# A transformer layer on one core: the turns' PSUM bank and the three banks of the maxima's scores become one round of four

**Profiler page.** The page is one execution under the profiler, slowest core; times in us unless marked ns, Lnnn a source line. Parts: engine busy times, 40 slices in busy tenths (PEclk is TensorE's granted clock), DMA queues, the critical chain, the costliest instruction groups (busy, mean ns, idle before and its releaser), DMA issues.

```text
span 584.7 us, 10273 instructions
## 1 busy us (share of the span) xinstructions
PE 528.2 (90%) x3459; PEld 216.1 (37%) x3459; DVE 440.8 (75%) x1299; ACT 353.2 (60%) x727; POOL 63.1 (11%) x64
## 2 busy tenths in 40 slices
PE   4966999898999998899999999989999999988991
PEld 2522333232432332323345433423223222234890
DVE  3695999887988988788768769888888880537615
ACT  0613555656667765566755657666776778954233
POOL 9400000000000000064000017200000000000041
PEclk9966999999999999999999999999999999998996
DMA  3489893300000210011000004300000000100024
GB/s 88 118 217 188 211 244 112 84 2 2 1 2 2 56 27 2 2 40 56 2 2 12 0 19 50 19 2 1 1 1 2 1 2 1 29 11 0 10 36 50
DMA packets 25793, 24.88 MB, mean 43 GB/s; under 512 B 2826, under 2 KB 23052, under 8 KB 25740
## 3 DMA queue, kind: packets, MB, share of 16 engines
q1 hardware_dynamic: 21660, 20.42, 14.6%
q0 software_dynamic: 1280, 2.62, 3.7%
q10 hardware_dynamic: 2800, 1.18, 0.8%
HBM read 16.81 MB, written 7.28 MB: 41 GB/s over the span
## 4 chain that ended last, share of the span: by engine, by line
issue 51%; PE 33%; DVE 8%; DMA 3%; POOL 2%; ACT 1%; ACTq 0%; SPq 0%; POOLq 0%; DVEq 0%
PE ring L1101 10%; PE acc L1138 9%; PE ring L1121 7%; DVE unused L811 2%; DVE part_max L806 2%; DMA qT<-maxT 2%; PE ms L1241 1%; PE ms L1235 1%; POOL back L601 1%; PE ring L1125 1%; DMA back<-exp_out,slot_out 1%; DMA wo<-in_L_attn_W_dkv 1%; POOL res L611 1%; PE ring L1080 1%; PE ms L1179 0%
## 5 line engine op out<-in xcount | busy, mean ns | idle before, releaser
L671 ACT ACTIVATE probs<-ring 128x512 f32<-128x512 f32 (+3 forms) x560 | 270.4, 536 | 142.8 <-PE ring L1125 80.7
L806 DVE TENSOR_REDUCE part_max<-ring 128x1 f32<-128x512 f32 x384 | 254.0, 685 | 41.7 <-PE ring L1101 38.8
L1101 PE MATMUL ring<-kT,qT 126*128 126x512 bf16 (+3 forms) x640 | 221.4, 359 | 11.4 <-DVE part_max L811 5.2
L1121 PE MATMUL ring<-qT,kT 128*128 128x512 bf16 (+3 forms) x640 | 214.3, 351 | 6.7 <-DMA qT<-maxT 4.9
L1138 PE MATMUL acc<-probs,v 128*9 128x512 f32 (+3 forms) x1280 | 147.4, 533 | 0.9 <-ACT yT L682 0.9
L811 DVE CUSTOM_DVE_ANT_0 unused<-ring,causal 128x128 bf16<-128x128 f32 (+3 forms) x256 | 120.0, 483 | 19.9 <-PE ring L1101 18.4
L1101 PEld LDWEIGHTS ring<-kT,qT 126*128 126x128 bf16 x640 | 61.8, 98 | 182.6 <-DVE part_max L806 103.8
L1121 PEld LDWEIGHTS ring<-qT,kT 128*128 128x128 bf16 x640 | 61.7, 98 | 47.3 <-ACT probs L669 15.7
L1125 PE MATMUL ring<-later,ident 128*128 128x128 bf16 x256 | 55.0, 219 | 0.0
L1138 PEld LDWEIGHTS acc<-probs,v 128*9 128x9 f32 x1280 | 19.0, 88 | 50.7 <-issue 26.7
L669 ACT ACTIVATE probs<-ring 128x1024 f32<-128x1024 f32 (+3 forms) x40 | 33.2, 899 | 3.0 <-issue 1.8
(11 more groups left out here) (188 smaller groups left out, 340.0 us busy)
## 6 DMA issues: line engine op xcount, KB each, us to landing
kT<-parts_k SPq DMA_DIRECT2D x9, 384.0 KB
qT<-parts_q SPq DMA_DIRECT2D x9, 384.0 KB
wi<-in_L_ffn_wi SPq DMA_DIRECT2D x1, 2048.0 KB, 19.7
parts_k<-wi SPq DMA_DIRECT2D x3, 384.0 KB, 4.6
parts_q<-wi SPq DMA_DIRECT2D x3, 384.0 KB, 5.8
kT<-parts_k SPq DMA_DIRECT2D x12, 96.0 KB
qT<-parts_q SPq DMA_DIRECT2D x12, 96.0 KB
x<-in_L_attn_x ACTq DMA_DIRECT2D x4, 256.0 KB, 4.2
```

What stands on the lines that cost most here:

```text
L671: nc.scalar.activation(probs[:, at, 0:width], ring[:, bank, 0:width], ACT.Exp).then_inc(exp_done, 1)
L806: nc.vector.tensor_reduce(dst, sc[i % SRING][:, :], AX.X, ALU.max).then_inc(sc_used, 1)
L1101: nc.tensor.matmul(sc[i % SRING][:, 0:w], qT[s % 2][0:MROW, head, qt * P:(qt + 1) * P], kT[0:MROW, head, c * QUERIES:c * QUERIES + w], sta ...
L1121: ins = nc.tensor.matmul(bank[:, 0:QUERIES - off], kT[:, head, j * P:(j + 1) * P], qT[s % 2][:, head, off:QUERIES], start=True, stop=True, ...
```

**Old kernel.**

- time, median of 3 runs: 585.12 us (584.89 to 587.71)
- span of the profiled execution: 584.7 us
- PE busy: 528.2 us, 90%
- PE weight loads busy: 216.1 us, 37%
- DVE busy: 440.8 us, 75%
- ACT busy: 353.2 us, 60%
- reductions of the items (L806, L811): 254.0 us x384 and 120.0 us x256
- matmuls of the items (L1101): 221.4 us x640, mean 359 ns

**Task.**

```python
c_kv = x @ W_dkv.T
q = (x @ W_dq.T @ W_uq.T).reshape(B, T, nh, hs)
q_lat = jnp.einsum('bqhd,hdl->bhql', q, k_eff)
attn = jnp.einsum('bhql,bkl->bhqk', q_lat, c_kv) / sqrt(hs)
attn = jax.nn.softmax(jnp.where(causal[None, None], attn, -jnp.inf), axis=-1)
y_lat = jnp.einsum('bhqk,bkl->bhql', attn, c_kv)
y = jnp.einsum('bhql,hld->bqhd', y_lat, v_eff).reshape(B, T, C)
x = layernorm(x + y)
...
gate, idx = jax.lax.top_k(softmax(x @ w_router), 2)
expert_in = jnp.einsum('gtec,gth->egch', dispatch, x)
h = relu(jnp.einsum('egch,ehf->egcf', expert_in, wi))
expert_out = jnp.einsum('egcf,efh->egch', h, wo)
y = jnp.einsum('gtec,egch->gth', combine, expert_out)
return layernorm(x + y)
```

**Change tried.** The function round_of_banks goes through items and turns in the order in which TensorE issues them and gives each the next of four banks: the three of the items and bank 7. Each waits for the reader of the last user of its bank, item or turn. The items ahead of the first step keep three banks; turns after the last item use bank 7 as before, and the turns of the tail keep their banks. Work, instructions and order of the engines stay.

```diff
--- before.py
+++ after.py
@@ -218,10 +218,37 @@
 TURN = {x: n for n, x in enumerate(TURNS)}
 TAIL_TURN = sum(1 for b in TASKS[:NSTEP + LAG] for x in b if x[0] in CONSUMER)
 TAIL_BANKS = (7, 0, 1, 2, 3, 4, 5)
+ROUND = (SRING, SRING + 1, SRING + 2, 7)
+
+
+def round_of_banks():
+
+    first = ITEMS_BEFORE[AHEAD] + EARLY
+    items, turns, follows, user = {}, {}, {}, {}
+    for i in range(first):
+        items[i] = ROUND[i % SRING]
+        follows["item", i] = user.get(items[i])
+        user[items[i]] = ("item", i)
+    order = []
+    for b in range(NSTEP + LAG):
+        order += [("item", i) for gap in WOVEN[b] for i in gap] if b < NSTEP else []
+        order += [("turn" if b <= max_step(UNITS - 1) else "last", TURN[x]) for x in TASKS[b] if x[0] in CONSUMER]
+    for n, (kind, i) in enumerate(order):
+        bank = 7 if kind == "last" else ROUND[n % len(ROUND)]
+        if kind == "item":
+            items[i] = bank
+        else:
+            kind, turns[i] = "turn", bank
+        follows[kind, i] = user.get(bank)
+        user[bank] = (kind, i)
+    return items, turns, follows
+
+
+ITEM_BANK, TURN_BANK, FOLLOWS = round_of_banks()
 
 
 def bank_of(n):
-    return 7 if n < TAIL_TURN else TAIL_BANKS[(n - TAIL_TURN) % len(TAIL_BANKS)]
+    return TURN_BANK[n] if n < TAIL_TURN else TAIL_BANKS[(n - TAIL_TURN) % len(TAIL_BANKS)]
 
 
 def emptied(n):
@@ -428,9 +455,19 @@
         def turn_bank(task):
             return BANKS[bank_of(TURN[task])]
 
+        def wait_for_reader(eng, user):
+
+            if user and user[0] == "item":
+                eng.wait_ge(sc_used, user[1] + 1)
+            if user and user[0] == "turn":
+                eng.wait_ge(empty[CONSUMER[TURNS[user[1]][0]]], emptied(user[1]))
+
         def take_bank(eng, task):
 
             n = TURN[task]
+            if n < TAIL_TURN:
+                wait_for_reader(eng, FOLLOWS["turn", n])
+                return
             before = [m for m in range(n) if bank_of(m) == bank_of(n)]
             if before:
                 eng.wait_ge(empty[CONSUMER[TURNS[before[-1]][0]]], emptied(before[-1]))
@@ -803,12 +840,12 @@
                 dve.wait_ge(sc_made, i + 1)
                 dst = part_max[u % 2][:, qt * HG + h, c:c + 1]
                 if c < super_of(u):
-                    nc.vector.tensor_reduce(dst, sc[i % SRING][:, :], AX.X, ALU.max).then_inc(sc_used, 1)
+                    nc.vector.tensor_reduce(dst, BANKS[ITEM_BANK[i]][:, :], AX.X, ALU.max).then_inc(sc_used, 1)
                 else:
                     w = (qt + 1) * P
                     if i >= 2:
                         dve.wait_ge(sc_used, i - 1)
-                    nc.vector.tensor_tensor_reduce(unused[i % 2][:, 0:w], sc[i % SRING][:, 0:w], causal[:, QUERIES - w:QUERIES], 1.0, 3 * BIG,
+                    nc.vector.tensor_tensor_reduce(unused[i % 2][:, 0:w], BANKS[ITEM_BANK[i]][:, 0:w], causal[:, QUERIES - w:QUERIES], 1.0, 3 * BIG,
                                                    ALU.add, ALU.max, dst).then_inc(sc_used, 1)
 
             def max_rows(u):
@@ -1095,10 +1132,9 @@
                     pe.wait_ge(kq_first[u], 16 * 2 * PARTS)
                 if i == ITEMS_BEFORE[u] and s and u == s * GROUPS:
                     pe.wait_ge(kq_in[s], 16 * 2 * PARTS)
-                if i >= SRING:
-                    pe.wait_ge(sc_used, i - SRING + 1)
+                wait_for_reader(pe, FOLLOWS["item", i])
                 w = QUERIES if c < s else (qt + 1) * P
-                nc.tensor.matmul(sc[i % SRING][:, 0:w], qT[s % 2][0:MROW, head, qt * P:(qt + 1) * P],
+                nc.tensor.matmul(BANKS[ITEM_BANK[i]][:, 0:w], qT[s % 2][0:MROW, head, qt * P:(qt + 1) * P],
                                  kT[0:MROW, head, c * QUERIES:c * QUERIES + w], start=True, stop=True).then_inc(sc_made, 1)
 
             def turn_max(u, bank):
```

**Forecast.** TensorE, VectorE and ScalarE were taken as one coupled pipeline from 60 to 480 us, with three tiles too few. A fifth of VectorE's 50.1 us wait, about 10 us, off 585.1 gave 575 us, range 562 to 586 us.

**Outcome.** Faster: a run takes 2.5% less time than it did.

| | before | after |
|---|---|---|
| time, median | 585.25 us (584.89 to 587.71) | 569.70 us (566.94 to 573.35) |
| span of the profiled execution | 584.7 us | 567.7 us |
| PE busy | 528.2 us, 90% | 519.7 us, 92% |
| DVE busy | 440.8 us, 75% | 439.2 us, 77% |
| ACT busy | 353.2 us, 60% | 351.4 us, 62% |

The ratio of the times is 0.9753, with a 95% interval of 0.9714 to 0.9792: 15.5 us less. The steps are numbered from 0 to 159, and step 138 is the last one with items. From step 139 to the end of the program the two profiled executions took 105.4 and 106.6 us, and from the start to step 0 51.1 and 48.3 us. The execution of a later kernel that brings back both waits which the change relaxed had 107.0 and 47.6 us there, so these differences are not the change's. The gain lies in the steps with items.

The account below looks back on a forecast made before the run.

Parts of the forecast that it names:

- the lead: From 60 to 480 us, a fourth place lets one more tile, 0.69 us of VectorE's work, wait; about 10 us back.
- a fifth of this: Share taken of VectorE's 50.1 us without a tile between 60 and 480 us: about 10 us.
- The wait that the prediction itself pointed at: Around 402 us VectorE releases a weight load, then idles 0.54 us until TensorE has delivered.
- that most of it would not come back: Much of the 50.1 us stays: TensorE's wait moves to VectorE's rate, or TensorE's work sets the pace from 280 to 340 us.
- the turns: A turn in the round waits for an earlier tile's reduction, and a tile four places on for the turn's reader.
- the strongest way to a slower kernel: Turns' readers hold banks longer: some 50 turns each stop TensorE 0.2 us more than gained, 10 us; 595 us; slower 0.11.

**Why the prediction was right, and which step of it missed.**

**The cause of the outcome.** The kernel took 569.7 us where 585.25 us had been measured, ratio 0.9753 [0.9714, 0.9792], and two separate waits make up the 15.5 us. TensorE may run four tiles ahead of VectorE's reductions instead of three: put back to three, with everything else as changed, the kernel took 578.36 us, 8.7 us more. And in six steps of the attention that have two turns, the second no longer waits for the reader of the first: with that wait alone put back it took 577.08 us, 7.4 us more. With both put back it took 585.25 us beside 584.77 us for the kernel before, ratio 1.0005 [0.9972, 1.0037]. So what else the change did, going round the four banks above all, has no price beyond this interval, some 2 us to either side.

**Right: the lead, with some luck in its size.** The prediction said that TensorE and VectorE held each other up, that VectorE sat without a tile for 50.1 us between 60 and 480 us, and that a fourth tile would bring back a fifth of this, 10 us. The fourth tile was worth 8.7 us. The fifth was a judgement that no row gave, so that the size came so near is in part luck. Between two kernels that differ in the lead alone (turns free in both), VectorE's wait for tiles fell from 48.1 to 41.5 us, 6.6 us. The trace shows how: in the step around 402 us the weight load of the last item waited 0.23 us for VectorE, and no longer does. The two groups of probs times v around it started 2.59 us apart, and 2.36 us after the change. With three tiles put back the 0.23 us are back too. The wait that the prediction itself pointed at, 0.86 us of a weight load behind the group, was not a cost: it lies under the running group and is the same after the change.

**Right, but with the wrong engine: that most of it would not come back.** The prediction said that late in the attention, where VectorE is busy for 51.46 of 60 us, TensorE's wait would move on to VectorE's rate. There TensorE's own work sets the pace. In the steps of full width without turns (115 to 118) a step took 2.77 to 2.78 us with three tiles of lead and with four (3.13 to 3.17 us with two). These are the four steps before and after the change, busy time of TensorE, its weight loads, VectorE, ScalarE and GpSimd:

```profile
413.27:424.36 11.09, 11.09 (x65) 3.27 (x64) 9.00 (x19) 7.68 (x15) 0.00 (x0) 1.00 0.01 1
```

```profile
395.58:406.68 11.10, 11.10 (x66) 3.28 (x65) 9.02 (x21) 7.69 (x15) 0.00 (x0) 1.00 0.01 1
```

TensorE is busy throughout, with starts of single matmuls 0.16 to 0.23 us apart and no wait that shows in them, and VectorE for 9.0 of 11.1 us; in each step it waits 0.41 us or more for TensorE behind the group, in both kernels. A longer lead cannot help there. It helped in the diagonal steps (those whose keys lie in the block of the queries) and just behind them: with four tiles instead of three outside the 45 steps that follow other work of VectorE's, the 40 diagonal steps there fell from 114.1 to 109.6 us, the 54 of full width only from 154.6 to 152.3 us. Between before and after, step 31 fell from 2.94 to 2.25 us, step 111 from 2.32 to 2.09 us, step 112 from 2.47 to 2.29 us.

**Missed: the turns.** The prediction counted the turns as a cost alone: a turn would wait for a reduction, and a tile for the turn's reader. For the strongest way to a slower kernel it priced this at 0.2 us for each of 50 turns. That price can't be seen: the kernel with both waits takes tiles and turns round the four banks all the same, and has the time of before. What it left out was that all turns had lain in one bank, so that two turns in a step had to wait for each other. The first of such a pair is mostly the transpose of the maxima. Its reader is ScalarE, which stands behind the exponentials of the step, copies for 0.25 us, issues a DMA for 0.65 us, and only then gives the bank back; TensorE stood for 1.44 us ahead of the second turn, with all scores and items behind it. The trace of the kernel before showed five of the six such waits, 2.5 + 2.5 + 1.4 = 6.4 us in total, in TensorE's own list of waits for ScalarE's queue. In time the six were worth 6.9 to 7.4 us, so within the noise they came back in full. The prediction said 10 us where 15.5 us were measured: this missing term of 6.9 us, less the 1.3 us by which the lead stayed under its 10 us.

The Trainium skill says on its page "PSUM — Partial Sum Buffer", section "Engine vs sequencer instructions", that the queues of ScalarE and VectorE are strictly first in, first out, and that TensorE's matmuls start and complete in program order. The trace agrees: ScalarE gave the bank back only behind the DMA that it had begun to issue at 299.77 us, and the scores that stand behind the expert's output in the program started after it, which began at 300.52 us.

**Not as I first read the two traces.** Of the 15.5 us, 9.2 us had gone in the 45 steps that follow other work of VectorE's (norms, maxima's rows, the router). That looked like a fourth tile which bridges VectorE's absences. But with the fourth tile in these 45 steps alone the kernel took 578.65 us, as with three tiles everywhere, and with it everywhere but there 568.45 us. All six steps with two turns lie among the 45, and they gave 0.44, 1.47, 1.50, 1.51, 1.15 and 0.78 us, 6.9 of the 9.2 us. Another 0.7 us is from step 62, where the clock differed. What is left for the fourth tile, in 38 steps, is 1.6 us.

**What stays open.** That the group of probs times v makes VectorE starve is read from the timeline, where VectorE's idle time follows the group; no kernel moved or split the group, so its share in the 8.7 us is argued, not shown. The sizes of the two parts have the clock of step 62 in them as well, as told in the last section: 1.1 to 1.5 us in a profiled execution, and how often it falls in the runs of each kernel isn't known. Without this step, the steps up to 138 took 6.3 to 8.1 us less by the lead and 6.9 to 8.7 us less by the turns, in single executions.

**What to carry to other kernels.**

Before resources that go round are joined, read the waits of each one by itself, for TensorE above all: here a wait of TensorE's matmuls for the reader of a bank was worth its full length, though it was small in the list. The weight loads' waits for VectorE fell by 34.3 us, from 138.9 to 104.6 us, where the lead was worth 8.7 us, because many of them lie under running matmuls. Before calling an engine the limit of a step, compare its busy time with the length of the step. Count how often two users of a single bank come in the same step, and how late their reader gives it back. And when a gain gathers in one kind of step, ask what else those steps have in common, and run the two halves apart.

**What the runs showed of the hardware.**

The lead is worth very different amounts from place to place: from two tiles to three 56.4 us (one run), from three to four 8.7 us, with reductions of 0.685 us each.

The granted clock of TensorE fell once between 60 and 480 us of the profiled execution of the kernel before, in the middle of the attention. These rows are three stretches of the busy time of each engine, the first of before, the others of after; the column behind the five engines is the granted clock:

```profile
246.00:249.40 3.40, 3.40 (x27) 1.38 (x20) 0.84 (x4) 0.91 (x3) 0.00 (x0) 0.50 0.00 0
```

```profile
232.00:236.00 4.00, 1.86 (x12) 0.31 (x10) 3.33 (x11) 2.01 (x6) 0.00 (x0) 1.00 0.01 2
236.00:240.00 4.00, 3.81 (x36) 1.30 (x32) 2.56 (x14) 2.04 (x5) 0.77 (x1) 1.00 0.00 0
```

The clock stood at 0.50, 1.2 GHz, for 3.4 us, just after TensorE had stood 1.46 us for ScalarE's probs, while the router's first two experts were chosen. In the kernel after it stood 2.14 us at the same place (its matmuls busy for 1.86 of 4.00 us), and kept its 2.4 GHz. All this is in step 62, and the other profiled executions separate two effects in it:

| step 62 (us) | three tiles of lead in it | four tiles |
|---|---|---|
| clock kept | 5.59 (three tiles everywhere, turns free), 5.59 (three only in the 45 steps behind VectorE's other work) | 5.99 (after), 5.99 (second turn of a step waits) |
| clock fell to 0.50 | 6.73 (before), 7.09 (both waits put back) | 7.10 (four tiles in those 45 steps alone) |

The lower clock costs 1.1 to 1.5 us. At full clock the fourth tile makes this one step 0.4 us longer. So of the 15.5 us between the two profiled executions some 1.1 us is the clock's. That the clock falls doesn't follow from this step's own lead, as each column has both cases. The causes told above rest on the medians of several runs.
